# Six stack DMAs of group 0 issued by ScalarE's queue instead of SyncE's, in a cross-attention block

## Chip, cores and metric

The kernel runs on one core of a Trainium2 chip. The metric is device time in microseconds (us), from launch to end of one execution; the profile is of one such execution. Engines: TensorE (PE in the rows), VectorE (DVE), ScalarE (ACT), GpSimd (POOL), and SyncE (SP), which here only waits on semaphores and issues DMAs. "SPq" rows are the SP queue's own instructions.

## The reference

Eight batches of 512 rows with 256 columns go through one transformer block with cross-attention (x gives the queries, ctx the keys and values), 16 heads of 16 columns, all in fp32:

```
q, k, v = x @ Wq + bq, ctx @ Wk + bk, ctx @ Wv + bv          # 16 heads
scores  = q k^T / 4, only keys j < query i; softmax; row 0 of the result set to 0
x1      = layer_norm(x + (softmax @ v) @ Wo + bo)
out     = layer_norm(x1 + relu(x1 @ W1 + b1) @ W2 + b2)      # W1: 256 x 1024
```

## The kernel before

**The work.** A pass (`iteration`, `rep` from -1 to 9) has four rounds, one for each group of four heads, and a round has ten slots. In slot s of round r TensorE computes a unit of transposed scores for exp of the current batch (`scores_for_exp`, L901); ScalarE turns it into `probs` (`exponentials`, L614), POOL clears the masked part (L496), and TensorE multiplies by V (L918). The units n0 to n9 (`scores_for_maxima`, L882) compute the same scores untransposed, two rounds ahead, so that VectorE can take row maxima (L716). The maxima are transposed ("mT", L937), made negative and split into two bf16 parts by ScalarE (L625) and VectorE (L776), and two small DMAs (`load_shift`, L415) put them as two more rows of `q_stack`, so that the scores for exp come out with the maximum taken off. Beside this run the projections and the feed-forward part: one batch's K and Q (L860, evicted by ScalarE at L634 and L659, VectorE at L784 and POOL at L510), "yT" (transposes of the normed rows, L925), "h0" to "h7" and "z0" to "z3" (L860). yT and h are evicted twice by ScalarE (L652 and L653), and VectorE forms the low part from the difference (L770).

**The stack.** Q and K of a batch are split in three bf16 parts each (`qk_part`: high, middle, low). Six products of parts (`Q_PARTS`, `K_PARTS`) give fp32-like accuracy, and are laid as six blocks of 16 partitions in `qk_stack`, so that one matmul sums all six. `load_stack(b, g)` builds this for one group: for each half e of the group (two heads) six DMAs, each 64 KB, SBUF to SBUF, with a semaphore per group and half (`stack_loaded[g][e]`, 96 when all six have landed). n0 of a group waits for half 0, n2 for half 1 (slots 0 and 2 of the unit's own count).

**Orders.** Each engine follows an order written out by hand: for each of the plans `FIRST` (rep below 1), `MAIN` (rep 1 to 7) and `LAST`, and for each engine, a list of four dictionaries, one per round, from slot to steps. Within a slot the exp or scores for exp come first, the steps after. ScalarE's `MAIN` rounds 1 and 2 (counted from 0) are:

```
{0: ["mid K0", "K1"], 1: ["mT", "mid Q0"], 2: ["Q1"], 3: ["AT0", "AT1", "o", "mid K1"], 4: ["mid Q1"]},
{0: ["mT"], 2: ["yT0", "yT1", "o"], 4: ["h0", "h1"], 6: ["h2"], 7: ["h3"]},
```

and TensorE's round 2 of `MAIN` begins `{1: ["pv13", "n0", "mT", "n1"], 2: ["yT0", "yT1", "n2", "n3", "pv2"], 4: ["n4", "h0", "h1"], ...`. In `FIRST` round 2 it begins `{1: ["pv13", "n0"], 2: ["pv2", "n1", "n2", "oT", ...`. TensorE's scores for exp of slot s wait for the exp of slot s - 2 (`exp_done`), as there are two PSUM banks.

**SP's queue.** In each pass SP issues, in order: round 0 the stack of group 3 of this batch, the shift for round 1, the residual rows; round 1 the shift for round 2, the next inputs, the stores of a finished batch, then the stack of group 0 of the next batch; round 2 the stack of group 1, then the shift for round 3; round 3 the stack of group 2, then the shift for the next pass. `load_stack` waits for all middle parts (`qk_mid`) before the first DMA of half 0 and for all low parts (`qk_lo`) before its fifth. Group 0's stack follows on the last middle part, and group 1's on the end of the scores for exp of round 1, which is then past, so the 24 issues run in one stretch. Half 0 and half 1 of group 0 are the first twelve of them.

Of the kernel before, what the change touches and what calls it, by code (L numbers as in the profile page):

```python
# [19 lines left out]
BATCHES, S, D, H, DK, FF = 8, 512, 256, 16, 16, 1024  # L20
# [16 lines left out]
Q_PARTS = (0, 0, 1, 1, 0, 2)  # L37
K_PARTS = (0, 1, 0, 1, 2, 0)
# [29 lines left out]
    ],  # L68
    "SCALAR": [
# [4 lines left out]
    ],  # L74
# [30 lines left out]
    ],  # L105
    "SCALAR": [
# [4 lines left out]
    ],  # L111
# [86 lines left out]
def batch_of(r, step):  # L198

    kind = step.split()[-1] if step.split()[0] in ("mid", "last") else step  # L200
    if kind in ("hi c", "lo c", "hi x", "lo x"):
        return 2 if r >= 2 else 1
    if kind[0] in "KQ":
        return 1
    if kind in UNITS:
        return 0 if r < 2 else 1
    if kind[0] == "V" or kind.startswith("keep") or kind == "pv0":
        return 0
    if kind == "mT":
        return 1 if r == GROUPS - 1 else 0  # L210
    if kind in ("oT", "o", "pv13", "pv2"):
        return -1 if r == 0 else 0
    if kind[0] == "z" or "2" in kind or kind.startswith("out"):
        return -1 if r >= 2 else -2
    return -1
# [19 lines left out]
def bass_xattn(nc, x_T_in, c_T_in, x, Wq, bq, Wk, bk, Wv, bv, Wo, bo, ln1_g, ln1_b, W1, b1, W2, b2, ln2_g, ln2_b, out):  # L235
# [8 lines left out]
    with ExitStack() as stack:  # L244
# [139 lines left out]
        def steps_of(engine, rep, r, s):  # L384

            return [step for step in plan(rep)[engine][r].get(s, []) if live(rep, batch_of(r, step))
                    and not (step[:2] in ("hi", "lo") and rep + batch_of(r, step) == 0)]

        block = stack.enter_context(nc.Block())


        @block.sync
        def _(sp):
# [4 lines left out]
            def load_stack(b, g):  # L398


                for e in range(2):
                    rows = slice(DK * (2 * g + e), DK * (2 * g + e + 1))
                    for i, (pq, pk) in enumerate(zip(Q_PARTS, K_PARTS)):
                        if e == 0 and i == 0:
                            sp.wait_ge(qk_mid, 4 * (b + 1))
                        if e == 0 and i == 4:
                            sp.wait_ge(qk_lo, 4 * (b + 1))
                        sp.dma_start(qk_stack[DK * i:DK * (i + 1), :, g, 2 * e:2 * e + 2, :].rearrange(  # L408
                                         "p a h n -> p a (h n)"),
                                     qk_part[rows, pq:pk + 4:pk + 3 - pq, :, :].rearrange("p a c n -> p a (c n)"))\  # L410
                          .then_inc(stack_loaded[g][e], 16)

            def load_shift(g, parity):
                for part in range(2):
# [177 lines left out]
        def _(act):  # L592
# [62 lines left out]
            def middle_part(it, rep, name):  # L655
                j, c = qk_order(rep).index(name), int(name[1])
                part = q_part if name[0] == "Q" else k_part
                wait_released(act, it, rep, round_of(rep, name), name)
                nc.scalar.activation(part[:, 1, c, :], rest[:, j % 2, :], ACT.Copy).then_inc(qk_mid, 1)  # L659

            def iteration(it, rep):
                for r in range(GROUPS):
                    n = 4 * it + r
                    for s in range(SLOTS):
                        if live(rep, 0):
                            exponentials(n, s)
                        for name in steps_of("SCALAR", rep, r, s):
                            if name == "o":
                                act.wait_ge(pv_done, 4 * n)
                                after(act, norm_step, 2 * (n - 2) + 1)  # L670
                                nc.scalar.activation(o_sb[:], o_ps[:], ACT.Copy).then_inc(o_copied, 1)
                            elif name.startswith("mid"):
                                middle_part(it, rep, name.split()[1])
                            elif name == "hi c":
                                wait_full(act, it, rep, round_of(rep, "V1"), "V1")
                                high_part(it + batch_of(r, name), c_loaded, c_T, c_in, c_hi)
                            elif name == "hi x":
                                high_part(it + 2, x_loaded, x_T, x_in, x_hi)
                            else:
                                read_scratch(it, rep, r, name)  # L680
                    if rep == -1 and r == 1:
                        for i in range(2, len(WEIGHTS)):
                            split_weights(i)
                        act.wait_ge(weight_lo, WEIGHTS_BY_DVE)
                        act.wait_ge(ff_weight_lo, 1)
                        act.wait_ge(const_loaded, 16 * 10)
# [344 lines left out]
```

## Time and profile before

| | us |
|---|---|
| median of 3 runs (638.4 to 639.09) | 638.48 |
| the profiled execution | 638.06 |
| its span | 636.3 |
| TensorE busy in the span | 573.2 (90%) |
| VectorE busy | 458.5 (72%) |
| ScalarE busy | 361.1 (57%) |
| GpSimd busy | 318.5 (50%) |
| mean granted clock of TensorE | 0.957 |

The span is that of the instructions; 1.8 us of the execution lie around it. In the rows a time stands first (us from the span's start), then the duration of the piece in us, the engine, line and operation, the tiles (out<-in), their shape, and how many instructions were merged into the row (x2). In brackets stands how long the engine was idle before the row and what ended that. Pass 0 (the first with scores for exp, batch 0) starts at about 50 us, pass 1 at about 100 us, and each further one takes about 70 us.

### The profile page before, as it was taken

The page shows a single profiled execution, that of the slowest core. Times are in us where ns is not written, and L with a number is a line of the kernel's source. Part 1 is how long each engine was busy: PE and PEld are TensorE (multiplying, and loading weights), DVE is VectorE, ACT ScalarE, POOL GpSimd, SP SyncE. Part 2 cuts the span into 40 slices and gives each one's busy share as a digit, 9 for nine tenths or more (in the row PEclk, how much of TensorE's full clock was granted, in tenths as well). Part 3 has the DMA queues.
Part 4 walks back from the last instruction along what each step waited for, and adds up shares of the span by engine and source line. Part 5 has one row for each costly group of instructions (what it writes and reads, how often), then busy time and mean ns, then how long its engine had stood idle before and what let it go on. Part 6 is the DMA issues. An engine that isn't in the chain of part 4 may idle for free.

```text
span 636.3 us, 12290 instructions
## 1 busy us (share of the span) xinstructions
PE 573.2 (90%) x4076; PEld 383.6 (60%) x4076; DVE 458.5 (72%) x1607; ACT 361.1 (57%) x647; POOL 318.5 (50%) x440
## 2 busy tenths in 40 slices
PE   6178979989999999999998999999999998899595
PEld 4015435746765677657765687567775675567475
DVE  2285778876789767986788768976798679645535
ACT  4403746777366854786376745686477734681260
POOL 6732515615485536814593537733692536254623
PEclk9657989999999999999999999999999999999788
DMA  8763454353317413443326312541315331100001
GB/s 261 163 104 62 109 94 77 102 89 51 50 37 167 72 27 72 129 73 50 53 82 137 65 33 54 147 74 32 66 59 96 51 51 51 52 1 18 18 0 34
DMA packets 39007, 47.10 MB, mean 74 GB/s; under 512 B 11168, under 2 KB 22304, under 8 KB 38944
## 3 DMA queue, kind: packets, MB, share of 16 engines
q1 hardware_dynamic: 38944, 46.31, 34.7%
q8 instruction: 33, 0.54, 0.4%
q14 instruction: 30, 0.25, 0.1%
HBM read 16.65 MB, written 4.19 MB: 33 GB/s over the span
## 4 chain that ended last, share of the span: by engine, by line
PE 62%; SPq 15%; DVE 7%; POOL 5%; ACT 4%; DMA 4%; issue 3%; POOLq 0%; DVEq 0%; ACTq 0%
PE scratch L860 36%; SPq L408 14%; PE o_ps L918 9%; PE scores_T L901 7%; PE scores L882 7%; PE scratch L925 3%; DMA qk_stack<-qk_part 2%; DVE scores L716 2%; ACT qk_part L659 1%; POOL c_T_lo L503 1%; DVE rest L784 1%; DVE z L748 1%; ACT qk_part L634 1%; ACT probs L614 1%; DMA qk_stack<-shift 1%
## 5 line engine op out<-in xcount | busy, mean ns | idle before, releaser
L716 DVE CUSTOM_DVE_ANT_0 scores<-scores,mask 128x384 f32<-128x384 f32 (+3 forms) x512 | 239.7, 511 | 63.7 <-PE scores L882 62.9
L614 ACT ACTIVATE probs<-scores_T 128x512 f32<-128x512 f32 x320 | 181.5, 595 | 138.4 <-PE scores_T L901 138.0
L496 POOL TENSOR_SCALAR_AFFINE_SELECT probs<-probs 128x512 f32<-128x512 f32 x128 | 83.7, 664 | 177.5 <-ACT probs L614 177.5
L882 PE MATMUL scores<-qk_stack 96*128 96x384 bf16 (+3 forms) x512 | 119.1, 314 | 28.4 <-DMA qk_stack<-qk_part 21.3
L901 PE MATMUL scores_T<-qk_stack 98*128 98x384 bf16 (+3 forms) x512 | 110.2, 305 | 5.7 <-DMA qk_stack<-shift 4.6
L882 PEld LDWEIGHTS scores<-qk_stack 96*128 96x128 bf16 x512 | 39.6, 99 | 80.7 <-DVE maxima L716 28.2
L918 PE MATMUL o_ps<-probs,v_aug 128*32 128x512 f32 (+3 forms) x1024 | 87.2, 442 | 0.0
L860 PE MATMUL scratch<-w_hi,hid_hi 128*128 128x256 f32 x256 | 74.8, 292 | 0.0
L901 PEld LDWEIGHTS scores_T<-qk_stack 98*128 98x128 bf16 x512 | 40.6, 98 | 53.7 <-issue 27.2
L860 PE MATMUL scratch<-w_lo,hid_hi 128*128 128x256 f32 x256 | 72.3, 282 | 0.0
L860 PE MATMUL scratch<-w_hi,hid_lo 128*128 128x256 f32 x256 | 72.2, 282 | 0.0
L716 DVE DVE_READ_ACCUMULATOR2_ANT maxima<- 128x1 f32 x512 | 71.5, 140 | 0.0
L515 POOL TENSOR_TENSOR rstd<-ve,minus_half 128x1 f32<-128x1 f32 (+1 forms) x48 | 29.0, 604 | 84.1 <-DVE ve L743 84.1
L770 DVE TENSOR_TENSOR hid_lo<-whole,hid_hi 128x512 fp32r<-128x512 f32 x64 | 48.4, 763 | 29.6 <-ACT hid_hi L653 29.6
L860 PE MATMUL scratch<-x_T_hi,w_hi 128*128 128x512 f32 x128 | 58.2, 455 | 2.8 <-DVE x_T_lo L770 2.7
L860 PE MATMUL scratch<-x_T_lo,w_hi 128*128 128x512 f32 x128 | 51.1, 399 | 0.0
L860 PE MATMUL scratch<-x_T_hi,w_lo 128*128 128x512 f32 x128 | 51.0, 399 | 0.0
L860 PEld LDWEIGHTS scratch<-w_hi,hid_hi 128*128 128x128 f32 x256 | 48.8, 190 | 3.1 <-issue 1.6
L652 ACT ACTIVATE whole<-scratch,b_col 128x512 f32<-128x512 f32 x64 | 44.0, 687 | 11.3 <-PE scratch L860 9.2
L860 PEld LDWEIGHTS scratch<-w_lo,hid_hi 128*128 128x128 f32 x256 | 48.9, 191 | 0.0
L860 PEld LDWEIGHTS scratch<-w_hi,hid_lo 128*128 128x128 f32 x256 | 48.8, 191 | 0.0
L918 PEld LDWEIGHTS o_ps<-probs,v_aug 128*32 128x32 f32 x1024 | 24.0, 109 | 40.0 <-issue 33.1
(120 smaller groups left out, 1052.3 us busy)
## 6 DMA issues: line engine op xcount, KB each, us to landing
qk_stack<-qk_part SPq DMA_DIRECT2D x384, 64.0 KB, 2.4
c_in<-in_ctx_T_dram SPq DMA_DIRECT2D x8, 512.0 KB, 4.8
x_in<-in_x_T_dram SPq DMA_DIRECT2D x8, 512.0 KB, 4.1
out_dram<-z SPq DMA_DIRECT2D x16, 256.0 KB, 3.3
y<-in_x_dram SPq DMA_DIRECT2D x7, 512.0 KB, 3.4
probs<-in_L_xattn_W_dram SPq DMA_DIRECT2D x1, 1024.0 KB, 9.9
v_aug<-in_L_xattn_W_dram SPq DMA_DIRECT2D x1, 1024.0 KB, 12.2
qk_stack<-shift SPq DMA_DIRECT2D x64, 4.0 KB, 1.7
```

The lines of the kernel that those rows point to most:

```text
L408: sp.dma_start(qk_stack[DK * i:DK * (i + 1), :, g, 2 * e:2 * e + 2, :].rearrange("p a h n -> p a (h n)"), qk_part[rows, pq:pk + 4:pk + 3 - ...
L496: nc.gpsimd.affine_select(out=part, in_=part, compare_op=ALU.is_gt, fill=0.0, base=0, pattern=[[0, GH], [1, P]], channel_multiplier=-1).th ...
L515: nc.gpsimd.tensor_tensor(rstd[:, lo:hi], ve[:, lo:hi], minus_half[:, 0:hi - lo], ALU.pow).then_inc(done, 1)
L614: nc.scalar.activation(dst, bank, ACT.Exp, scale=SCALE).then_inc(exp_done, 1)
L652: nc.scalar.activation(whole[:, j % 2, :], src, **how)
L716: last = nc.vector.tensor_tensor_reduce(bank[:, at:at + w], bank[:, at:at + w], earlier, 1.0, LOWEST, ALU.add, ALU.max, top[:, h, qt:qt + 1])
L770: nc.vector.tensor_tensor(lo[:, k, :], whole[:, j % 2, :], hi[:, k, :].bitcast(fp32), ALU.subtract).then_inc(whole_lo, 1)
L860: last = nc.tensor.matmul(dst, lhs[a][k], rhs[b][k], start=(k == 0 and i == 0), stop=(k == chunks - 1 and i == 2))
L882: last = nc.tensor.matmul(bank[:, at:at + w], q_stack[0:STACK, g, h, P * qt:P * qt + P], k_stack[0:STACK, g, h, 0:w], start=True, stop=True)
L901: last = nc.tensor.matmul(bank[:, at:at + S - P * kt], k_stack[0:SHIFTED, r, h, P * kt:P * kt + P], q_stack[0:SHIFTED, r, h, P * kt:S], st ...
L918: last = nc.tensor.matmul(o_ps[32 * j:32 * j + 32, P * kt:S], v_aug[:, kt, head, :], probs[:, j, SEG[kt]:SEG[kt] + S - P * kt], start=(kt ...
L925: last = nc.tensor.transpose(dst[:, P * t:P * t + P], src, ident[:])
```

## The change

The six DMAs of half 1 of group 0 leave `load_stack` and become a step "stack" of ScalarE in round 1, slot 9, of `FIRST` and `MAIN`. `batch_of` gives the step offset 1, so it is live in passes -1 to 6. SP's queue keeps half 0 of group 0 and both halves of the other groups. The DMAs themselves are the same, through a helper.

```diff
     "SCALAR": [                                        # FIRST
-        {0: ["AT0", "K1", "mid Q0", "mT", "AT1", "Q1"], 1: ["mid K1", "mid Q1"], 5: ["o"]},
+        {0: ["AT0", "K1", "mid Q0", "mT", "AT1", "Q1"], 1: ["mid K1", "mid Q1"], 5: ["o"], 9: ["stack"]},
...
     "SCALAR": [                                        # MAIN
-        {0: ["mid K0", "K1"], 1: ["mT", "mid Q0"], 2: ["Q1"], 3: ["AT0", "AT1", "o", "mid K1"], 4: ["mid Q1"]},
+        {0: ["mid K0", "K1"], 1: ["mT", "mid Q0"], 2: ["Q1"], 3: ["AT0", "AT1", "o", "mid K1"], 4: ["mid Q1"],
+         9: ["stack"]},
...
-    if kind[0] in "KQ":
+    if kind[0] in "KQ" or kind == "stack":
         return 1
...
+        def load_product(queue, g, e, i):
+            pq, pk = Q_PARTS[i], K_PARTS[i]
+            rows = slice(DK * (2 * g + e), DK * (2 * g + e + 1))
+            queue.dma_start(qk_stack[DK * i:DK * (i + 1), :, g, 2 * e:2 * e + 2, :].rearrange("p a h n -> p a (h n)"),
+                            qk_part[rows, pq:pk + 4:pk + 3 - pq, :, :].rearrange("p a c n -> p a (c n)"))\
+                 .then_inc(stack_loaded[g][e], 16)
...
-                for e in range(2):
+                for e in range(1 if g == 0 else 2):
+                    for i in range(len(Q_PARTS)):
                         if e == 0 and i == 0:
                             sp.wait_ge(qk_mid, 4 * (b + 1))
                         if e == 0 and i == 4:
                             sp.wait_ge(qk_lo, 4 * (b + 1))
+                        load_product(sp, g, e, i)
...
+                            elif name == "stack":
+                                act.wait_ge(qk_hi, 4 * (it + 2))
+                                act.wait_ge(qk_mid, 4 * (it + 2))
+                                act.wait_ge(qk_lo, 4 * (it + 2))
+                                for i in range(len(Q_PARTS)):
+                                    load_product(nc.scalar, 0, 1, i)
```

## Rows read from the trace of the kernel before

**Rows 1.** Busy us (PE, PEld, DVE, ACT, POOL), clock, DMA share, GB/s; chain by line.

```profile
194.00:264.00 70.00, 68.52 (x511) 46.90 (x511) 55.89 (x201) 44.16 (x82) 38.47 (x55) 1.00 0.38 78
...
PE scratch L860 36%; SPq L408 14%; PE o_ps L918 9%; PE scores_T L901 7%; PE scores L882 7%; PE scratch L925 3%; DMA qk_stack<-qk_part 2%; DVE scores L716 2%; ACT qk_part L659 1%; POOL c_T_lo L503 1%; DVE rest L784 1%; DVE z L748 1%; ACT qk_part L634 1%; ACT probs L614 1%; DMA qk_stack<-shift 1%
```

**Rows 2.** Waits, whole span: us in total, times, longest us.

```profile
PE scores L882 <- DMA qk_stack<-qk_part: 21.3, 11, 14.5
```

**Rows 3.** Timeline of the start: SP, TensorE, VectorE and POOL.

```profile
20.23 27.78 SPq L408 DMA_DIRECT2D qk_stack<-qk_part  x36
48.05 1.22 SPq L415 DMA_DIRECT2D qk_stack<-shift  x2
...
34.38 1.04 PE L882 MATMUL scores<-qk_stack 96*128 96x512 bf16 x2 [0.99 <-DMA qk_stack<-qk_part]
...
47.68 0.61 PE L882 MATMUL scores<-qk_stack 96*128 96x256 bf16 x2 [0.20 <-DVE maxima L716]
50.51 0.58 PE L901 MATMUL scores_T<-qk_stack 98*128 98x512 bf16 x1 [2.22 <-DMA qk_stack<-shift]
...
33.00 0.70 DVE L716 CUSTOM_DVE_ANT_0 scores<-scores,mask 128x512 f32<-128x512 f32 x1 [10.36 <-PE scores L882]
...
44.99 0.27 DVE L776 SCALAR_TENSOR_TENSOR shift<-scratch,shift 16x128 bf16<-16x128 f32 x1
...
43.56 2.76 POOL L503 TENSOR_TENSOR x_T_lo<-x_in,x_T_hi 128x256 fp32r<-128x256 f32 x4 [10.21 <-ACT x_T_hi L600]
```

**Rows 4.** Timeline of pass 0, rounds 1 to 3: SP, ScalarE, TensorE, VectorE.

```profile
87.53 1.23 SPq L415 DMA_DIRECT2D qk_stack<-shift  x2
...
76.76 0.60 ACT L614 ACTIVATE probs<-scores_T 128x512 f32<-128x512 f32 x1 [0.17 <-PE scores_T L901]
...
79.66 0.38 PE L901 MATMUL scores_T<-qk_stack 98*128 98x512 bf16 x1
...
87.41 0.39 PE L882 MATMUL scores<-qk_stack 96*128 96x256 bf16 x2
89.92 0.60 PE L901 MATMUL scores_T<-qk_stack 98*128 98x512 bf16 x1 [2.12 <-DMA qk_stack<-shift]
...
84.70 0.27 DVE L776 SCALAR_TENSOR_TENSOR shift<-scratch,shift 16x128 bf16<-16x128 f32 x1
```

**Rows 5.** The stretch of 24 stack issues in pass 2, and n2's data landing (chain).

```profile
194.78 15.75 SPq L408 DMA_DIRECT2D qk_stack<-qk_part  x24
...
202.21 2.35 DMA qk_stack<-qk_part
```

**Rows 6.** Timeline of ScalarE in pass 2, end of round 1 and start of round 2.

```profile
198.07 1.08 ACT L614 ACTIVATE probs<-scores_T 128x512 f32<-128x512 f32 x2 [1.29 <-PE scores_T L901]
200.12 0.60 ACT L614 ACTIVATE probs<-scores_T 128x512 f32<-128x512 f32 x1 [0.96 <-PE scores_T L901]
202.18 0.27 ACT L625 ACTIVATE shift<-scratch 16x128 bf16<-16x128 f32 x1 [1.46 <-PE scratch L937]
...
203.78 0.78 ACT L652 ACTIVATE whole<-scratch,b1n_col,g_col 128x512 f32<-128x512 f32 x1 [0.38 <-PE scratch L925]
```

**Rows 7.** Timeline of TensorE (n2) and VectorE (second half of yT) in pass 2.

```profile
204.61 0.60 PE L882 MATMUL scores<-qk_stack 96*128 96x512 bf16 x2 [0.43 <-DMA qk_stack<-qk_part]
...
206.59 0.69 DVE L770 TENSOR_TENSOR x_T_lo<-whole,x_T_hi 128x512 fp32r<-128x512 f32 x1 [0.25 <-ACT x_T_hi L653]
```

**Rows 8.** The same in pass 1: TensorE (n2), VectorE (both halves of yT), ScalarE (second yT eviction).

```profile
134.95 0.61 PE L882 MATMUL scores<-qk_stack 96*128 96x512 bf16 x2 [1.29 <-DMA qk_stack<-qk_part]
...
135.99 1.29 DVE L770 TENSOR_TENSOR x_T_lo<-whole,x_T_hi 128x512 fp32r<-128x512 f32 x2
...
135.26 0.78 ACT L653 ACTIVATE x_T_hi<-scratch,b1n_col,g_col 128x512 fp32r<-128x512 f32 x1
```

**Rows 9.** Instructions that write qk_stack, DMA issues: ns min/median/max, first and last start us.

```profile
L408 SPq DMA_DIRECT2D qk_stack<-qk_part x384: 585/595/2649, 20.2 to 522.5; - x192
L415 SPq DMA_DIRECT2D qk_stack<-shift x64: 502/589/594, 48.1 to 550.3; - x64
```

More of the change, by code:

```diff
@@ L398, in load_stack @@
             def load_stack(b, g):
-                for e in range(2):
-                    rows = slice(DK * (2 * g + e), DK * (2 * g + e + 1))
-                    for i, (pq, pk) in enumerate(zip(Q_PARTS, K_PARTS)):
+                for e in range(1 if g == 0 else 2):
+                    for i in range(len(Q_PARTS)):
                         if e == 0 and i == 0:
@@ L407, in load_stack @@
                             sp.wait_ge(qk_lo, 4 * (b + 1))
[L408 to L411, printed above, removed]
+                        load_product(sp, g, e, i)
             def load_shift(g, parity):
```

## The prediction

> **What bounds the kernel.** I read the busy time by stretch first, then the waits, then the queues around the place of the change. In the 70 us of one batch TensorE is busy for 68.5 us at the full granted clock [rows 1], so time is won only where TensorE stands still, and lost wherever something new holds it. The chain of waits is mostly matmul lines, with one exception: 14% of it is SP's queue at L408, the issuing of the stack DMAs [rows 1]. The waits say where that is: TensorE waited for stack data 11 times, 21.3 us in all, 14.5 us of it once, at the start [rows 2]. So SP matters in three places.
>
> First, the start. From 20.23 us SP issues 36 stack DMAs without a pause, until 48.01; only then do the two shift DMAs of group 0 go out, TensorE's first scores for exp wait 2.22 us for them and start at 50.51. Their data had been ready since 45.26 (L776), and TensorE's own work ahead ended at 48.29 [rows 3]. Second, batch 0: 24 stack DMAs in a row hold back the shift of the next round to 87.53 us, though VectorE had it at 84.97, and TensorE waits 2.12 us [rows 4]. Third, every later batch has a wait of n2 in the third round for the second half of group 0: 0.43 us where the stretch of 24 went as usual [rows 5, 7] (four batches, from 194, 264, 404 and 474 us, show 0.34 to 0.58), and 1.29 us in the batch from 124 us [rows 8], with the one from 334 us like it.
>
> **What the change moves.** In each of the 8 passes that load a batch, 6 of SP's 48 stack issues go to ScalarE, 48 of 384 in all. The data, its 64 KB pieces and semaphores stay. The VectorE and POOL queues get nothing. On SP the six are no longer ahead of group 1's twelve issues and the following shift. On ScalarE they come with three waits after the round's last exp and ahead of the next round's first exp, the mT copy and the yT evictions.
>
> The **price of an issue** is 595 ns for 64 KB and 589 ns for the 4 KB shift [rows 9], so it goes by the instruction and hardly by its data. In a stretch of 24 they come every 15.75 / 24 = 0.656 us, gaps and slow ones included [rows 5]. The trace has no DMA issued by ScalarE. I bound one from below by the cheapest SP issue of this tile family, 0.50 us, and from above by two queues that take strict turns, 2 x 0.656 = 1.31 us. I take 0.656: the same instruction with the same operands, nearest to L408. For its three waits I take 0.15 us, an estimate of one such gap as stands between SP's issues (0.635 - 0.595 = 0.04 us) and a little for each. The block is 6 x 0.656 + 0.15 = 4.1 us.
>
> SP's relief is 6 x 0.635 = 3.8 us per pass (0.595 and a gap of 0.04, the spacing at L408). The row against it: landing takes 2.4 us, an issue 0.6 [rows 5, 9], and still SP's 24 issues are what fills the stretch. The Trainium skill, DMA: Bandwidth & Descriptors, section Issuing engines are not separate DMA queues, says that starting DMAs on several engines saves only the sequencer's time, usually small beside the DMA. By that rule the change would give almost nothing; in this trace the sequencer's time is the larger part of the stretch.
>
> **Start.** SP reaches the shift 3.8 us earlier, at 44.2, so it then waits for VectorE's 45.26. The second shift issue starts at 45.9 and lands at 47.6 (48.69 to 50.38 was 1.7 us); TensorE is free at 48.3. The gain is 50.5 - 48.3 = **2.2 us**. The end of TensorE's units may move: n2's wait of 0.99 us [rows 3] can go, but ScalarE's transfers run beside the first half's, whose landing starts n0, and may delay it by as much. Bounds: 1.2 and 3.0 us. ScalarE's block also puts off its weight splits by 4 us, and with them VectorE's and POOL's; VectorE idled 10.36 us before its first unit and POOL 10.21 us before 43.56 [rows 3], so I cost that at nothing (up to 4 us off the gain if that cover were gone).
>
> **Batch 0.** The last exp of the round starts at 76.76; ScalarE issues from 76.83 to 80.93. The next exp, 0.60 us, ends at 81.5, and the scores for exp of slot 2, which ran at 79.66, need it: +1.9 us. The data lands about 1 us later than before, which stays under this. The delay runs through round 3: VectorE's shift is ready at 84.97 + 1.9 = 86.9 and, SP being free, lands at about 89.3; TensorE's units end at 87.8 + 1.8 = 89.6 (0.1 to 0.2 us of VectorE's idle time absorbed). The scores start at 89.6 in place of 89.92: **gain 0.3 us**, bounds 0.8 gained and 1.5 lost.
>
> **Batches with a usual stretch (four).** The pair of exps at 198.07 takes 1.08 us [rows 6], so its second starts at 198.55. The block runs from 198.62 to 202.72, where ScalarE had exp at 200.12 and then idled 1.46 us. It then still has exp (0.48 us to the next start), mT and two exps (202.18 to the eviction is 1.33 us when nothing idles) and comes to the yT eviction at 204.53 instead of 203.78: +0.75 us. The stack half lands at 198.77 + 5 x 0.656 + 2.35 = 204.4, for 204.56 before: n2 gets no help. VectorE waits 0.25 us for the second yT eviction already [rows 7], and TensorE's h0 for VectorE, so **0.75 us is lost in each, 3.0 in all**. Bounds per batch: nothing, if an issue is cheap (0.5 us) or another wait covers it, and 1.3, if an issue also waits until the exp ahead of it is finished.
>
> **Batches at 124 and 334 us.** n2 waits 1.3 us less, but the yT evictions come 0.75 us later: the second would end at 136.04 + 0.75 = 136.79 and VectorE's half at 137.5, for 137.28 before [rows 8]. **0.2 us lost in each, 0.4 in all**; bounds 0.6 gained, 0.8 lost.
>
> The sum: -2.2 - 0.3 + 3.0 + 0.4 = **+0.9 us**. The profiled execution took 638.06 us (span 636.3), 0.4 below the median of 638.48. On the median that is 639.4 us. A measurement of this kernel can tell about 0.2%, 1.3 us, from no change, so this counts as within.
>
> **Rivals.** *A, the queues hold each other up (slower).* ScalarE issues while SP issues group 1's twelve. If an issue locks something that both need, it costs more than 0.656 us on both. For: nothing in the trace has two issuers. Against: 4 KB and 64 KB cost the same [rows 9], so the part that grows with descriptors is not seen; the transfers themselves keep the DMA engines busy for 38% of a batch [rows 1]. Each 0.1 us more per issue adds 0.6 us to the block, in seven batches 4.2 us. The decision lies just above the price that I took, at 0.665 us per issue, above which the whole is slower by over 0.2%. At 0.85 us it gives 639.4 + 8 = 647.5; with strict turns, at 1.31 us, 639.4 + 27 = 667. The Trainium skill, Perfetto Trace Analysis, section DMA Instruction — HWDGE, says the descriptor block is shared by the two issuing sequencers and locked by one at a time. By that, this rival holds with the price between these two. 0.33 for 641 to 650 by this or a plainly dearer ScalarE issue, 0.05 for more.
>
> *B, the block is covered (faster).* With 0.5 us an issue the block is 3.15 us, ends at 201.8, and the yT evictions keep their place: the four batches lose nothing, the two gain about 0.5 us each, batch 0 gains 0.6 and the start 2.2: 638.48 - 3.8 = 634.7. Part of the way (losses halved by later idle time on ScalarE) gives 636.5. For: ScalarE is idle for 37% of a batch [rows 1]. Against: in just this stretch the idle time [rows 6] is 0.96 + 1.46 + 0.38 = 2.8 us, less than 4.1. 0.27.
>
> *C, the change does not do what it says.* The step stands in slot 9 of both tables in use and is live in passes -1 to 6; 48 issues must move. Excluded but for an error of mine: 0.01.
>
> **How the numbers follow.** The forecast case has 0.34, with its own range 637.2 to 641; of it 0.22 lies within 0.2%, 0.03 below and 0.09 above. B gives 0.25 faster and 0.02 within, A 0.37 slower and 0.01 within, C 0.01 within. Together faster 0.28, same 0.26, slower 0.46. The 8-in-10 range runs from 635.2, which leaves out B's best end, to 648, which leaves out strict turns.
>
> **What would show it.** The page must list 48 issues at ScalarE's queue and 336 at SP's. Right: about 0.6 to 0.66 us for each; the first scores for exp near 48.3 us instead of 50.51 with no wait for the shift; in each later batch exp after the block at +2.6 us, VectorE's wait for the second yT eviction grown from 0.25 to about 1 us, n2's wait for the DMA gone or small, and batches of 70.5 instead of 69.8 us. Wrong: issues of 0.8 us and more on either queue (A); evictions at their old places (B); the start not moved, which would mean that the first half's landing went up by the 2 us that SP saved.

## Result: 1.9% slower, outside the range

The changed kernel took 652.09 us (median of 4 runs, 645.15 to 654.66), the kernel before 638.79 us on the same chip (4 runs). The ratio is 1.019, 95% interval 1.011 to 1.027. Forecast were 639.4 us, no change that can be told, and a range up to 648.0. The profiled execution is the slowest of the four: it took 654.66 us with a span of 652.9 us, 16.6 us more than before, where the medians differ by 13.3 us; the mean granted clock of TensorE fell from 0.957 to 0.940 (the fastest of the four, 645.15 us, had 0.952).

I read the profile after in four steps: is the price of an issue as forecast, where do the microseconds arise, what does TensorE wait for there, and what do the DMA engines do meanwhile.

**The issues.** The instructions that write `qk_stack`, DMA issues only (ns min/median/max, first and last start; the columns of [rows 9]):

```profile
L394 SPq DMA_DIRECT2D qk_stack<-qk_part x336: 585/594/2357, 20.0 to 536.4; - x168
L394 ACTq DMA_DIRECT2D qk_stack<-qk_part x48: 592/634/1494, 21.4 to 494.4; - x48
```

The 48 moved as the diff says. One costs 0.634 us on ScalarE, and on SP it is still 0.594 us, though two queues now issue side by side. The page's list of DMA issues has what did change, the last column, from issue to landing in us:

```profile
qk_stack<-qk_part SPq DMA_DIRECT2D x336, 64.0 KB, 2.4
...
qk_stack<-qk_part ACTq DMA_DIRECT2D x48, 64.0 KB, 3.6
```

The same 64 KB that SP's transfers bring in 2.4 us take 3.6 us on ScalarE's queue. But SP's 2.4 us is the median of all its 336. Those that it issues beside ScalarE's six are as late; the DMA issues of the stretch from 416.6 to 420.6 us (pass 5):

```profile
qk_stack<-qk_part SPq DMA_DIRECT2D x7, 64.0 KB, 3.9
qk_stack<-qk_part ACTq DMA_DIRECT2D x6, 64.0 KB, 4.0
```

In the seven stretches of passes 0 to 6 SP's median is 2.8 to 3.9 us, for 2.3 to 2.4 us in the same stretches before. So it is not ScalarE's queue that is slow: both are, while both are at work.

**Where the time arises.** The mT copy of ScalarE (L625 before, L630 after) comes once a round. Its start after less its start before, in us, at the round where a pass's delay has settled ("start" is the copy at 58.5 us before):

```
                     start   pass 0   1      2      3      4      5       6      last pass
changed              -0.41   2.25     6.75   7.36   7.77   8.02   12.64   13.89  15.51
changed, other chip  -0.80   1.47     3.78   6.01   6.47   9.52   10.03   13.21  14.73
```

In the first line passes 2, 3 and 4 cost 0.6, 0.4 and 0.3 us, as a block on ScalarE might, but pass 0 costs 2.7, pass 1 4.5, pass 5 4.6 and pass 6 1.3 us. The second line is the same kernel run again (an experiment below): the sum is alike, yet there passes 4 and 6 are among the dear ones, 3.1 and 3.2 us, and pass 5 is cheap. So the loss is not a fixed price per pass.

**What TensorE waits for.** The waits of the whole span (us in total, times, longest):

```profile
ACT probs L619 <- issue: 24.7, 7, 4.1
...
PE scores L893 <- DMA qk_stack<-qk_part: 27.4, 9, 16.9
...
PE scores_T L912 <- ACT probs L619: 8.6, 11, 1.9
```

ScalarE stands in its own queue for 3.5 us a pass (24.7 / 7). TensorE's wait for the stack, 21.3 us before [rows 2], is 27.4: it grew where SP's relief was to shrink it (16.9 us of it is the one wait at the start, 14.5 before). Pass 2, one of the cheap ones, shows the forecast's mechanism on ScalarE:

```profile
205.13 0.61 ACTq L394 DMA_DIRECT2D qk_stack<-qk_part  x1
205.33 0.59 ACT L619 ACTIVATE probs<-scores_T 128x512 f32<-128x512 f32 x1
205.77 3.68 ACTq L394 DMA_DIRECT2D qk_stack<-qk_part  x5
209.56 0.60 ACT L619 ACTIVATE probs<-scores_T 128x512 f32<-128x512 f32 x1 [3.64 <-issue]
```

The block is 4.3 us long (205.13 to 209.45). The chain of waits tells how it goes on from the last issue:

```profile
208.70 3.28 DMA qk_stack<-qk_part
211.98 0.05 issue
212.03 0.61 PE scores L893 x2
```

3.28 us stands in the place of the 2.35 us of [rows 5]. TensorE in pass 1, at the columns of [rows 8]:

```profile
134.51 0.38 PE L893 MATMUL scores<-qk_stack 96*128 96x512 bf16 x1
136.47 0.39 PE L912 MATMUL scores_T<-qk_stack 98*128 98x512 bf16 x1 [1.58 <-ACT probs L619]
136.70 1.04 PE L936 MATMUL scratch<-ident,y 128*128 128x128 f32 x8
139.58 1.04 PE L893 MATMUL scores<-qk_stack 96*128 96x512 bf16 x2 [1.84 <-DMA qk_stack<-qk_part]
140.55 1.08 PE L929 MATMUL o_ps<-probs,v_aug 128*32 128x256 f32 x8
141.56 1.03 PE L912 MATMUL scores_T<-qk_stack 98*128 98x512 bf16 x3
142.39 0.63 PE L893 MATMUL scores<-qk_stack 96*128 96x384 bf16 x2
```

Two waits, 1.58 us for the block on ScalarE and 1.84 us for the stack, lie around 1.3 us of work. And the pair of n2 that took 0.61 us in [rows 8] takes 1.04 us: the clock has fallen. By stretch (columns as in [rows 1]):

```profile
132.00:136.00 4.00, 2.64 (x25) 0.76 (x21) 3.97 (x18) 0.18 (x1) 1.88 (x3) 1.00 0.80 160
136.00:140.00 4.00, 1.69 (x11) 1.14 (x11) 0.96 (x5) 4.00 (x8) 0.00 (x0) 0.70 0.88 133
140.00:144.00 4.00, 4.00 (x18) 1.83 (x17) 3.45 (x10) 1.78 (x4) 0.64 (x1) 0.50 0.16 23
...
418.00:420.00 2.00, 1.82 (x19) 0.52 (x18) 1.97 (x13) 0.00 (x0) 1.53 (x3) 1.00 0.90 180
420.00:422.00 2.00, 1.11 (x7) 0.74 (x8) 2.00 (x7) 1.28 (x4) 0.00 (x0) 1.00 1.09 151
422.00:424.80 2.80, 0.64 (x6) 0.40 (x4) 0.60 (x3) 2.80 (x5) 0.00 (x0) 0.91 1.07 137
424.00:428.00 4.00, 3.19 (x15) 0.94 (x16) 2.55 (x6) 2.16 (x5) 0.00 (x0) 0.54 0.48 72
```

The reader is to see three things. TensorE is busy 2.64 and 1.69 us of 4 in the two stretches from 132 us. Behind that it works all 4.00 us from 140, but at the granted clock 0.50, which is 1.2 in place of 2.4 GHz; the clock had fallen at 138 us, at the start of the second wait. And while it waits, the DMA engines are busy 0.88 to 1.09 of the time. SP's queue alone holds them at 0.62 with 100 GB/s in the trace of before (stack pieces only):

```profile
206.00:208.00 2.00, 2.00 (x11) 1.26 (x10) 1.75 (x5) 2.00 (x4) 0.30 (x1) 1.00 0.62 100
```

Two queues would ask for twice that, 1.24; they get 1.09 and 1.07, full, at 151 and 137 GB/s.

The clock stood at 0.50 for 6.8 us from 83, 138 and 424 us and for 3.4 us from 551 us; before, it did so between the start and the end only for 3.4 us from 90 us. The stretch at 551 us is not to be put down to the change. It follows a wait of 1.50 us for VectorE, which is in the trace of before as well, with the clock at 1.00; and in experiments 4 and 10, where ScalarE issues its six at the start alone and not at all, half clock follows it again from 534 and 537 us. Half of the other three stretches, 10.2 us, is the most that their slower matmuls can have cost of the 16.6 us, and the one before had its share of up to 1.7 us.

**The start.** Rows of TensorE and SP that answer [rows 3]; SP's first:

```profile
20.01 24.57 SPq L394 DMA_DIRECT2D qk_stack<-qk_part  x30
47.03 1.21 SPq L420 DMA_DIRECT2D qk_stack<-shift  x2
...
34.60 1.03 PE L893 MATMUL scores<-qk_stack 96*128 96x512 bf16 x2 [16.94 <-DMA qk_stack<-qk_part]
...
49.42 0.61 PE L893 MATMUL scores<-qk_stack 96*128 96x256 bf16 x2 [0.21 <-DVE maxima L727]
49.82 0.63 PE L912 MATMUL scores_T<-qk_stack 98*128 98x512 bf16 x1
```

SP is done at 44.58 in place of 48.01, and the wait for the shift is gone. But n0 starts at 34.60, where it had started at 32.36, and the units behind it come later too, the last at 49.42 for 47.68. So the scores for exp start at 49.82 in place of 50.51, only 0.7 us earlier. The row of n0 before:

```profile
32.36 1.03 PE L882 MATMUL scores<-qk_stack 96*128 96x512 bf16 x2 [14.45 <-DMA qk_stack<-qk_part]
```

### The profile page after: what moved, and what is told of

The parts are those of the page before. It is cut to its first block, busy times and chain, and to the rows that moved or that the text cites. A ratio compares the mean times of both kernels' runs of the same rounds, so it can differ in the third digit from the quotient of the medians.

```text
span 652.9 us, 12298 instructions
## 1 busy us (share of the span) xinstructions
PE 582.3 (89%) x4076; PEld 389.2 (60%) x4076; DVE 457.6 (70%) x1607; ACT 361.0 (55%) x647; POOL 318.6 (49%) x440
## 4 chain that ended last, share of the span: by engine, by line
PE 65%; POOL 10%; DVE 7%; DMA 7%; ACTq 3%; issue 3%; ACT 3%; SPq 2%; POOLq 0%; DVEq 0%
PE scratch L871 36%; PE o_ps L929 9%; PE scores_T L912 8%; PE scores L893 8%; DMA qk_stack<-qk_part 6%; ACTq L394 3%; PE scratch L936 3%; DVE scores L727 3%; POOL c_T_lo L508 3%; SPq L394 2%; POOL y L555 2%; POOL z L526 1%; POOL rstd L520 1%; POOL qk_part L515 1%; ACT c_T_hi L605 1%
## 5 line engine op out<-in xcount | busy, mean ns | idle before, releaser
L893 PE MATMUL scores<-qk_stack 96*128 96x384 bf16 (+3 forms) x512 | 120.6, 318 | 35.0 <-DMA qk_stack<-qk_part 27.4
L912 PE MATMUL scores_T<-qk_stack 98*128 98x384 bf16 (+3 forms) x512 | 111.6, 308 | 10.3 <-ACT probs L619 8.6
L929 PE MATMUL o_ps<-probs,v_aug 128*32 128x512 f32 (+3 forms) x1024 | 89.1, 450 | 0.0
```

The costliest lines, as they stand in the source:

```text
L893: last = nc.tensor.matmul(bank[:, at:at + w], q_stack[0:STACK, g, h, P * qt:P * qt + P], k_stack[0:STACK, g, h, 0:w], start=True, stop=True)
L912: last = nc.tensor.matmul(bank[:, at:at + S - P * kt], k_stack[0:SHIFTED, r, h, P * kt:P * kt + P], q_stack[0:SHIFTED, r, h, P * kt:S], st ...
L929: last = nc.tensor.matmul(o_ps[32 * j:32 * j + 32, P * kt:S], v_aug[:, kt, head, :], probs[:, j, SEG[kt]:SEG[kt] + S - P * kt], start=(kt ...
```

## The experiments

Ratios are to the kernel before on the same chip, with 95% intervals. "Passes 1 to 6" is the growth of the mT difference from the round that ends pass 0 to the one that ends pass 6, against the trace of before. Such a difference of two single traces is uncertain by up to 1 us: experiment 10's kernel leaves passes 1 to 6 as they were, and there it moved by 0.8 us between 100 and 510 us.

### 1. Keep the two queues apart

The changed kernel; from pass 1 on SP holds group 1's stack back until ScalarE's six have landed. Nothing else moves.

```diff
                         after(sp, st_full, SLOTS * n)
                         sp.sem_inc(sp_passed)
+                        if g == 1 and rep >= 1:
+                            sp.wait_ge(stack_loaded[0][1], 96 * (it + off + 1))
```

> Edit: the changed kernel, but from pass 1 on SP issues group 1's twelve stack DMAs only when ScalarE's six of group 0 have landed, so that the two queues never move stack data together there. Theory (transfers collide): with both queues feeding them, the DMA engines were 0.9 to 1.09 busy at 137 to 192 GB/s, ScalarE's transfers landed after 3.6 us (median) instead of 2.4, n2 waited up to 2.2 us, and where TensorE had stood still for long its granted clock fell to half for 6.8 us. Alone they should land in about 2.4 us in passes 1 to 6, no half-clock stretch should be left between 100 and 560 us, and of the 11 us that passes 1 to 6 lost only the block on ScalarE's queue is left, 0.4 to 0.7 us each: about 643 to 646 us. Rival (a transfer issued by ScalarE's queue lands later by itself, or the issue is dearer): landing stays at 3.4 us or more and the time at 650 or so.

Measured: 642.54 us, ratio 1.0042 (1.0019 to 1.0065). Passes 1 to 6 cost 1.7 us in place of 11.6, though ScalarE's block is all there, and the transfers land again as SP's do:

```profile
qk_stack<-qk_part ACTq DMA_DIRECT2D x48, 64.0 KB, 2.5
```

In pass 2 n2 no longer waits for the stack, and TensorE's wait for exp is 0.26 us. Pass 0, where SP was not held, kept its landing of 3.8 us and its stretch at half clock (6.8 us from 80 us). Two of 3.4 us, from 135 and 538 us, came where none was expected. Some 10 us of the loss (11.6 less 1.7) went with the one thing taken away, that SP's transfers run beside ScalarE's six.

### 2. The block alone

The kernel before, with SP as it was. ScalarE gets six DMAs of 1 KB in the same slots, with the same three waits.

```diff
+                            elif name == "tiny":
+                                act.wait_ge(qk_hi, 4 * (it + 2))
+                                act.wait_ge(qk_mid, 4 * (it + 2))
+                                act.wait_ge(qk_lo, 4 * (it + 2))
...
+                                for i in range(len(Q_PARTS)):
+                                    at = 32 * (6 * (rep + 1) + i)
+                                    nc.scalar.dma_start(q_stack[P - DK:P].rearrange("p g h n -> p (g h n)")[:, at:at + 32],
+                                                        mask[0:DK, 0, 0:32])\
+                                      .then_inc(spare_loaded, 16)
```

> Edit: the kernel before, SP issuing all twelve of group 0, and at the place of the change six tiny DMAs (16 rows of 64 B) on ScalarE's queue, into rows that no matmul reads. The block on ScalarE's queue alone, without the load on the DMA engines and without SP's relief. Theory: six issues of 0.6 us hold the queue as long as the changed kernel's did, so each of passes 1 to 6 loses 0.5 to 0.8 us and pass 0 about 1 us: 642 to 645 us, with no half-clock stretch beyond those of the kernel before. Rival (the block itself is what costs 13 us, through TensorE's idle time at the scores for exp): 650 us or more.

Measured: 643.52 us, ratio 1.0036 (1.0004 to 1.0069). Passes 1 to 6 cost 1.7 us, the same as in experiment 1. In passes 2 to 6 0.5 to 0.8 us are lost at the mT of the next round, and 0.3 to 1.0 us given back a round later, so that these five passes together cost 0.5 us; 1.2 us are lost in pass 1. There TensorE waited 1.53 us for exp, and 3.4 us at half clock followed from 135 us, as in experiment 1. That stretch, and one from 538 us, were not expected. An issue cost as much as one of 64 KB:

```profile
L683 ACTq DMA_DIRECT2D qk_stack<-mask x48: 514/615/1500, 21.5 to 484.1; - x48
```

The block is thus a true cost, 0.3 us a pass in the mean, and about a seventh of the loss in these passes (1.7 of 11.6).

### 3. The block and the load

As experiment 2, but the six DMAs are full 64 KB copies from `qk_part` into free rows of `qk_stack`. SP still issues all its 24 beside them.

```diff
+                                    pq, pk = Q_PARTS[i], K_PARTS[i]
...
+                                    nc.scalar.dma_start(
+                                        qk_stack[P - DK:P, :, i // 2, 2 * (i % 2):2 * (i % 2) + 2, :].rearrange("p a h n -> p a (h n)"),
+                                        qk_part[DK:2 * DK, pq:pk + 4:pk + 3 - pq, :, :].rearrange("p a c n -> p a (c n)"))\
```

> Edit: as e2_block_alone, but ScalarE's six DMAs are of full size (64 KB each, copies of stack data into rows that no matmul reads), beside SP's twelve. It has the block and the load on the DMA engines, and no relief of SP. Theory (the collision of transfers is the larger part of the loss): n2's data, now in SP's queue but landing among ScalarE's, comes 0.5 to 2 us later than with the tiny ones, and the time is 4 to 10 us above e2_block_alone's (whose ratio was 1.0036): ratio 1.010 to 1.019. Rival (the block alone rules): ratio 1.002 to 1.007, as e2_block_alone.

Measured: 674.89 us, ratio 1.0543 (1.0509 to 1.0578), clock 0.921; more than any theory gave it. Passes 1 to 6 cost 33 us, for 1.7 with the small copies, and half clock (6.8 to 10.2 us) follows in every pass. In pass 2 n2's data took 4.26 us to land, and the stretches around the wait read:

```profile
209.00:212.00 3.00, 2.22 (x21) 0.68 (x20) 2.96 (x16) 0.00 (x0) 1.52 (x3) 1.00 0.91 130
212.00:216.00 4.00, 1.26 (x9) 1.01 (x9) 1.70 (x6) 3.44 (x7) 0.00 (x0) 0.99 0.94 103
216.00:220.00 4.00, 2.71 (x13) 0.63 (x14) 2.07 (x5) 1.51 (x4) 0.00 (x0) 0.50 0.70 125
```

A share of 0.94 goes with 103 GB/s, for which one queue needs 0.62. (These six copies all write the same 16 partitions, which the change's don't, so their size is not that of the change.) The median issue was hardly dearer (0.623 us), but the median hides the last ones of each block. ScalarE's last issue took 1.3 to 1.4 us in six of the seven blocks of passes 0 to 6, the blocks 4.9 to 6.1 us (5.2 in the mean, for 4.0 in experiment 2), and SP's issues beside them rose too; on the chain in pass 2:

```profile
210.47 1.07 SPq L409
...
211.58 1.36 SPq L409
...
212.98 4.26 DMA qk_stack<-qk_part
```

What changed from experiment 2 is the size of the six copies, with the rows that they read and write. So it is the data under way from two queues that makes the difference, through late landings and, where enough is under way, through dearer issues on both queues.

### 4. Only the first of the eight

ScalarE issues the six in pass -1 alone; SP does the other seven passes as before.

```diff
-                for e in range(1 if g == 0 else 2):
+                for e in range(1 if g == 0 and b == 0 else 2):
...
-                            elif name == "stack":
+                            elif name == "stack" and rep >= 0:
+                                pass
+                            elif name == "stack":
```

> Edit: ScalarE issues its six only in pass -1 (the start); in all later passes SP issues all twelve as before. Theory: the start gains only the 0.7 us that the changed kernel's trace shows, as the first half's data lands 2.2 us later (34.6 for 32.4 us) when both queues feed the engines beside the 1 MB of inputs; all else is as before: about 637.5 to 638.3 us, the first scores for exp at 49.6 to 49.9 us. Rival (SP's queue alone bounds the start, as I forecast): first scores at 48.3 us, 636.5 us.

Measured: 638.84 us, ratio 0.9983 (0.9956 to 1.0009). The mT of 58.5 us comes 1.7 us earlier, the first scores for exp 0.8 us (49.69), and n0 again later, at 34.46. From there to the end of pass 6 little moves (-1.7 to -1.3 us). The part of the change that was to pay is worth at most some 0.4% by the interval, and may be nothing. Pass 0 is here as before, and yet 6.8 us at half clock followed its wait for the shift (from 87 us), where the trace of before has 3.4 us.

### 5. The six spread over slots

The changed kernel; in `MAIN` the six go out in slots 5, 7 and 9 and in the next round's slot 0, one or two at a time. `FIRST` keeps its block.

```diff
-         9: ["stack"]},
-        {0: ["mT"], 2: ["yT0"...
+         5: ["stack 0"], 7: ["stack 1", "stack 2"], 9: ["stack 3", "stack 4"]},
+        {0: ["stack 5", "mT"], 2: ["yT0"...
```

> Edit: the changed kernel, but in passes 1 to 6 ScalarE's six issues are spread over its idle gaps: one after the exp of slot 5, two after slot 7, two after slot 9, one after the first exp of the next round. FIRST passes as in the changed kernel. Theory: the gaps (0.46, 1.29, 0.96 and 1.46 us in the kernel before) take the 3.9 us of issues, so the block is gone, and the transfers spread over 6 us collide less: ScalarE's half lands before n2 wants it, no half-clock stretch in passes 1 to 6, about 0 to 0.4 us gained in each against before. The losses of pass 0 (3.4 us) stay: 638 to 642 us. Rival (collision in the DMA engines rules whatever the spacing): n2 still waits over 1 us in most passes, half-clock stretches stay, 648 us or more.

Measured: 641.47 us, ratio 1.0027 (1.0000 to 1.0053). Passes 1 to 6 now show a gain of 1.0 us in this trace; what is lost is lost in pass 0, 2.1 us, where the block stayed:

```profile
80.00:84.00 4.00, 1.94 (x10) 0.40 (x10) 0.94 (x3) 2.27 (x4) 0.00 (x0) 0.77 1.09 146
84.00:88.00 4.00, 3.13 (x12) 2.02 (x13) 2.04 (x6) 0.78 (x2) 0.02 (x1) 0.50 0.51 67
136.00:140.00 4.00, 3.65 (x22) 1.89 (x22) 3.27 (x9) 3.77 (x7) 0.55 (x1) 1.00 0.61 103
```

In pass 0 the share is 1.09 and TensorE works 1.94 of 4 us, then half clock; at the place of pass 1 there is neither.

### 6. The changed kernel again

On another chip, no edit.

> Edit: none; the changed kernel once more, on the chip of the next three runs. The theory (collision of the two queues' transfers, and a half-clock stretch after a long wait of n2) expects it 1.3 to 2.7% slower than before, with several stretches of half clock between 80 and 560 us, and ScalarE's transfers landing after 3 us or more. Rival (its 1.9% were the other chip's): within 0.5%.

Measured: 650.55 us, ratio 1.0162 (1.0126 to 1.0199). ScalarE's six landed in 3.2 to 3.8 us (medians by pass, behind the start), half clock came from 82, 136, 208, 352, 498 and 550 us. The loss and its size repeat; which passes carry it does not.

### 7. Is it the clock or the wait?

The changed kernel, with ten matmuls of 384 columns, whose result is overwritten, ahead of n2 in the round of the wait, so that TensorE is not idle there.

```diff
+                if r == 2 and s == 2 and it >= 0:
+                    after(pe, nat_read, SLOTS * m + s - 1)
+                    for _ in range(FILL):
+                        nc.tensor.matmul(bank[:, 0:3 * P], mask[:, 0, :], mask_row[:, 0:3 * P], start=True, stop=True)
```

> Edit: the changed kernel, with ten 384-column bf16 matmuls (1.6 us) on TensorE ahead of n2 of group 0, from pass 0 on, into the bank that n2 then overwrites, so that TensorE works through most of its wait for ScalarE's half. They add nothing to the result. Theory (the half clock that follows the wait costs 3.4 us each time, beyond the wait itself): the stretches of half clock between 80 and 560 us go, each pass that had one gains 2.5 to 3.4 us, each pass whose wait was only 0.5 us loses about 1.1 us; in all 3 to 9 us less than the changed kernel's. Rival (the clock is a companion and not the cost, the wait alone is): no stretch goes or the time rises by the 11 us of the fillers less the waits.

Measured: 651.51 us, ratio 1.0179 (1.0144 to 1.0215), where the changed kernel had 650.55 us on the same chip; the 3 to 9 us did not come. The clock rose to 0.953 and the half-clock stretches between start and end shrank to four of 3.4 us. But the fillers took 2.41 us in pass 1, for the 1.6 that they were to take, as the clock had fallen at 135 us, after the wait for exp and ahead of them:

```profile
134.87 0.61 PE L917 MATMUL scores_T<-qk_stack 98*128 98x512 bf16 x1 [1.73 <-ACT probs L620]
136.97 2.41 PE L885 MATMUL scores<-mask 128*128 128x384 bf16 x10
```

As the time did not move, the fillers must have cost about what the better clock gave back; that is inferred, and the test did not part the wait from the clock.

### 8. SP's relief alone

The changed kernel, in which from pass 0 on nobody loads half 1 of group 0: n2 and the others read the first batch's data. It leaves out 42 of the 384 loads.

```diff
+                            elif name == "stack" and rep >= 0:
+                                pass
...
-                                act.wait_ge(stack_loaded[g][e], 96 * (it + 1))
+                                act.wait_ge(stack_loaded[g][e], 96 if (g, e) == (0, 1) else 96 * (it + 1))
```

> Edit: the changed kernel, but from pass 0 on nobody loads half 1 of group 0 (neither the six DMAs nor n2's wait for them); the scores of two heads of that group are then computed from the first batch's stack. It leaves out 42 of 384 stack DMAs and shows the most that SP's relief can bring. Theory: pass 0's wait of 2.1 us for the shift goes down to 0.5 or less, n2's waits of 0.4 to 1.3 us go, nothing blocks ScalarE and nothing collides: 2.0 us in pass 0 and 0.2 to 0.6 us in each of passes 1 to 6, plus the start's gain: 3 to 6 us less than before (0.5 to 1.0%). Rival (VectorE or ScalarE ends these stretches anyway): under 2 us.

Measured: 635.41 us, ratio 0.9929 (0.9902 to 0.9956). Pass 0 gains 3.0 us, passes 1 to 6 together 0.4 us. This bounds the idea from above: were the six transfers of passes 0 to 6 free, they would be worth 0.7% (1.0% by the interval), nearly all of it in pass 0.

### 9 to 11. Versions that keep the parts that paid

The first takes ScalarE for pass -1, SP for pass 0 and the spread slots in `MAIN`.

```diff
-                for e in range(1 if g == 0 else 2):
+                for e in range(1 if g == 0 and b != 1 else 2):
...
+                            elif name == "stack" and rep == 0:
+                                pass
```

> Edit: ScalarE's six as one block in pass -1 only, by SP in pass 0, spread over ScalarE's gaps in passes 1 to 6 (as in e4_spread). Theory: the start's gain of e3_start_only (1.7 us in its trace), no loss in pass 0, and 1.0 us gained over passes 1 to 6 as e4_spread's trace shows add up: 2 to 3.5 us less than before, 0.3 to 0.55%. Rival (the spread issues still hold TensorE and no more than the start's gain is left): 0.2% or less.

Measured: 638.37 us, ratio 0.9989 (0.9965 to 1.0013). Over passes 1 to 6, with the same spread slots, this trace loses 0.6 us where experiment 5's gained 1.0 us, so that gain did not repeat.

The second leaves ScalarE out. In the kernel before SP sends the shift between the two halves of the stack, in the start and in pass 0.

```diff
+                        split = (rep, r) in ((-1, 3), (0, 2), (0, 3))
+                        load_stack(it + off, g, (0,) if split else (0, 1))
                     if live(rep, batch_of(r, "mT")):
                         wait_released(sp, it, rep, r, "mT")
                         load_shift((r + 1) % GROUPS, (r + 1) % 2)
+                    if split:
+                        load_stack(it + off, g, (1,))
```

> Edit: the kernel before, ScalarE issuing nothing; SP sends the shift between the two halves of the stack ahead of it in three places only (pass -1 round 3, pass 0 rounds 2 and 3), so the wait for the shift goes without a second queue. Theory (SP's order bounds the start and pass 0, and nothing collides with one queue): the first scores for exp come at 48.3 to 48.6 us in place of 50.5, pass 0's wait of 2.1 us for the shift goes, 3.5 to 4.5 us less than before (0.55 to 0.7%). Rival (the freed time is taken by the next wait there, VectorE's or that for half 1 of the later group): 0.3% or less.

Measured: 638.62 us, ratio 0.9987 (0.9963 to 1.0012). The scores for exp started at 48.70 us for 50.51, without a wait for the shift. At the mT of 88.18 us (92.47 before) 4.3 us were won; over the next round 5.2 were lost:

```profile
90.46 0.61 PE L887 MATMUL scores<-qk_stack 96*128 96x512 bf16 x1 [2.32 <-DMA qk_stack<-qk_part]
```

```profile
88.00:92.00 4.00, 1.68 (x11) 0.50 (x13) 1.42 (x5) 1.22 (x3) 0.00 (x0) 0.68 0.63 104
92.00:96.00 4.00, 4.00 (x28) 1.23 (x21) 1.76 (x7) 0.77 (x2) 0.63 (x1) 0.50 0.28 44
```

The first fence is TensorE's timeline, the second the stretches. The shift came sooner, the half stack behind it later, TensorE stood 2.32 us for that, and half clock (10.2 us from 89 us) followed here as well, with one queue only. (Behind the wait for the shift that stood here before, it was 3.4 us, and 6.8 us in experiment 4.)

The third joins both: the order of SP at the start and in pass 0, the spread slots in `MAIN`.

```diff
-                for e in range(1 if g == 0 else 2):
+                for e in halves[:1] if g == 0 and b > 1 else halves:
```

> Edit: as e9_sp_order, and in passes 1 to 6 ScalarE's six issues of group 0's second half spread over its gaps (as in e4_spread). Theory: the 1.0 us that e4_spread's trace gained over passes 1 to 6 comes on top of e9_sp_order: 4.5 to 5.5 us less than before. Rival (e8_mix, which did not gain it: +0.6 us over the same passes): no better than e9_sp_order, or worse by up to 1.5 us.

Measured: 639.47 us, ratio 0.9985 (0.9963 to 1.0007). The 2 to 5.5 us that the three were to gain did not come. None of them can be told from the kernel before, and none is recommended.

## Why the prediction was wrong

**Right: the price of an issue and the block.** Forecast were 0.656 us and a block of 4.1 us; measured 0.634 us, and blocks of 3.9 to 4.8 us in passes 0 to 6, 4.16 in the mean (5.2 at the start). Also right: SP's relief (3.4 of 3.8 us at the start), no wait for the shift there, and the sign of the block's cost. Its size was put too high: 0.75 us in four passes and 0.2 in two, 3.4 us in all, where experiments 1 and 2 give 1.7 us, as half of it and more is made up in the round behind.

**The step that failed: when the data lands.** In pass 0 I wrote "the data lands about 1 us later than before, which stays under this", and in the later batches I worked with the landing of [rows 5], 2.35 us. That row is from a trace in which one queue feeds the DMA engines. With two, it took 3.6 us in the median (3.28 on the chain in pass 2), on top of the later issue, and SP's pieces beside them 2.8 to 3.9 us. In the two passes where n2's wait was to become 1.3 us shorter, it is longer: 1.84 us for 1.29 in pass 1, 1.38 for 1.31 in pass 4. Experiment 1 shows the cause: the same block, the same transfers, but not side by side, gives 2.5 us and takes back 10 us. Experiments 2 and 3 show it from the other side, 1.7 us without the load and 33 with it.

The trace of before had the number, and I read it over too long a stretch. Against a mutual hold-up I set the DMA share of 0.38 in [rows 1], the mean of a batch of 70 us. Where SP alone issues the stack it is 0.62, and twice 0.62 is more than the engines have. The size follows as well, as an estimate after the fact: while ScalarE issues its six, both queues issue about twelve pieces, 0.79 MB, in 4.3 us; at the 144 GB/s between the two full stretches they take 5.5 us, 1.2 us more. The landing grew from 2.4 to 3.6 us. What makes the engines full is not the bytes alone: from 194 to 198 us before, with input loads and stores beside the stack, a share of 0.97 moved 288 GB/s. Whether the SBUF-to-SBUF pieces hold each other up in the engines or at the partitions, which pieces of both queues write at once, no run separates.

The Trainium skill, DMA: Bandwidth & Descriptors, section Issuing engines are not separate DMA queues, says that transfers started by several engines run on the same 16 DMA engines and interleave. I used that section's other half, on the sequencer's time, and showed from the rows that here this time is large. By the half that I left out, ScalarE's transfers share with SP's; experiments 1 and 3 agree with it, 2.5 us apart and 4.26 us together.

**The second step: what a stand-still costs.** Every term of my sum priced a wait at its own length. But TensorE came back at the granted clock 0.50 where two waits fell together, and also behind some single ones (1.72 us in pass 0 of experiment 2, with 3.4 us at half clock from 84 us), so in pass 1 a new wait of 1.58 us for the block and 0.55 us more for the data made a loss of 4.5 us. The trace of before had one such stretch between start and end, from 90 us, right behind the wait of 2.12 us of [rows 4], and I did not ask what came ahead of it. How the loss of 16.6 us divides between waits and clock stays open, as experiment 7 did not part them; the clock's part in passes 0 to 6 is 10.2 us at most.

**Start and pass 0.** Forecast were gains of 2.2 and 0.3 us. At the start the scores for exp came 0.7 us earlier, since n0 began 2.2 us later. I had named this delay and bounded it with 1.2 us of gain left; the true one was twice what I allowed. The mT difference in pass 0 is a loss of 2.7 us: TensorE waited 1.89 us for exp, 1.71 us for the stack, and then ran at half clock.

**The rivals.** A had the side and, nearly, the time (641 to 650 us), but not the mechanism that I wrote for it: neither queue's issue became clearly dearer. Taken as the prediction takes it, out of the whole block, the price is (4.16 - 0.15) / 6 = 0.67 us, right at the deciding 0.665; but experiment 1 has nearly that block, and costs 1.7 us in passes 1 to 6. The hold-up is in the transfers. The Trainium skill, Perfetto Trace Analysis, section DMA Instruction — HWDGE, has the descriptor block locked by one sequencer at a time; of such a lock the medians of 0.594 and 0.634 us show next to nothing here. B, the covered block, needed issues of 0.5 us and a gain. Half of its reason is there, as later idle time takes back part of the block, but the block alone is slower by 0.04 to 0.7% (experiment 2), and no version that does all its loads came out faster.

Open is also why some passes fall to half clock and others don't. In the two executions of the same kernel they differ, so it is decided by little, as the wait of 1.50 us for VectorE shows, which is followed by half clock in some traces and not in that of before; but no run here shows by what.

## What to carry over

Before a DMA is moved to an idle engine's queue, look at the DMA share in the stretch where it will run, not at the mean: here one queue already took 0.62 of the engines, a second one beside it overfilled them, and the consumer waited longer. Move it to where the share is low, or spread it over slots (experiment 5 turned a loss of 11.6 us in passes 1 to 6 into nothing that can be told from zero, 1.0 us gained there and 0.6 lost in experiment 9). And where a change adds two short waits of TensorE close to each other, price the clock as well: here 2.1 us of added waits ended as a loss of 4.5 us, with 6.8 us at half clock behind them.

## What was not expected of the hardware

- Two queues with 64 KB pieces within SBUF overfill the 16 DMA engines: a share of 1.07 to 1.09 at 137 to 151 GB/s, where one queue has 0.62 at 100 GB/s. A byte also takes more of the engines' time then, 0.72 to 0.78 per 100 GB/s for 0.62.
- An issue on ScalarE costs nearly the same for 1 KB (0.615 us) as for 64 KB (0.634 us), and the six make SP's no dearer (0.595 us before, 0.594 beside them). With six more 64 KB copies under way (experiment 3) the last issues of a block took 0.9 to 1.4 us on both queues.
- Two waits of TensorE with 1.3 us of work between them (pass 1) went with 6.8 us at half clock, from the start of the second wait on; behind the wait the engine was busy without a pause. A wait of 1.5 to 2.1 us alone, or with one under 0.6 us ahead of it, was followed by 3.4 us at half clock (1.72 us in experiment 2, 2.12 us before), by 6.8 us (2.08 us in experiment 4) or by none (1.50 us before).
